# A perceiver layer with experts: the first expert's lead by token block, weight pieces split earlier, and the shared experts' outputs summed in PSUM

### What is the reference?

```python
x = x + xattn(ctx, ctx, layernorm(x))        # softmax(q k^T / sqrt(D)) v, projections 512x512
n = layernorm(x)
x = x + (n @ W1 + causal_conv(n, table) @ W2 + bias)       # depthwise, 21 taps
n = layernorm(x)
ffn = lambda n, w1, w2, w3: (silu(n @ w1.T) * (n @ w3.T)) @ w2.T     # hidden width 1024
logits = n @ router_w.T + expert_bias
rw, sel = top_k(logits, 2); rw = softmax(rw)
out = sum(ffn(n, shared[i]) for i in (0, 1)) + sum(combine[e] * ffn(n, routed[e]) for e in range(8))
x = x + out
```

### Which lines change?

Seven things change together.

1. Weight pieces 0 to 7 (all of expert 0 and two of expert 1) land in the order of a ring of landing buffers and are split before the loop over the experts; before, five pieces were (the fifth and sixth by both engines only partly). Pieces 0 and 1 are loaded before the last group's first transpose, pieces 2 and 3 before its last one, and ScalarE splits pieces 0 to 3 before the attention's last product is done.
2. Hi and lo of a piece in the ring lie in the same tensor, so that expert 0 has one and expert 1 the other.
3. `SPLITS` is set anew: the wide experts split more, the experts with few rows two pieces.
4. The mixing projection takes the last two channel blocks by token block, so that the first block's sum is done first.
5. Each token block's normalised rows are turned into a PSUM bank of its own, and the lead goes by token block (128 columns a matmul instead of 256), with the lo weights ahead of the lo rows.
6. The two shared experts add up in the same PSUM banks, and one combine reads the sum.
7. The expert with 102 rows also takes its second product with its rows as columns, to be turned back later (`turned_out`). The loads of squares and two routing steps come at other places.

```diff
-FIRST = 17
+FIRST = 19
-SPLITS = {0: {1: [(0, 5), (1, 0)], 3: [(1, 1)], 4: [(1, 2)], 5: [(1, 3)], 7: [(1, 4)]},
-          1: {1: [(1, 5)], 2: [(2, 0)], 3: [(2, 1)], 4: [(2, 2)], 5: [(2, 3)], 6: [(2, 4), (2, 5)], 7: [(3, 0)]},
-          2: {2: [(3, 1)], 3: [(3, 2)], 4: [(3, 3)], 5: [(3, 4)], 7: [(3, 5)]},
-          3: {1: [(4, 0)], 2: [(4, 1)], 3: [(4, 2), (4, 3)], 4: [(4, 4), (4, 5)], 6: [(5, 0)]},
-          4: {0: [(5, 1)], 3: [(5, 2)], 4: [(5, 3)], 5: [(5, 4)], 6: [(5, 5)], 7: [(6, 0)]},
-          5: {0: [(6, 1)], 2: [(6, 2)], 3: [(6, 3)], 4: [(6, 4)], 5: [(6, 5), (7, 0)], 7: [(7, 1)]},
-          6: {0: [(7, 2)], 2: [(7, 3)], 7: [(7, 4)]},
+SPLITS = {0: {1: [(1, 1)], 3: [(1, 2)], 4: [(1, 3)], 6: [(1, 4)], 7: [(1, 5)]},
+          1: {0: [(2, 0)], 1: [(2, 1)], 2: [(2, 2)], 3: [(2, 3)], 5: [(2, 4)], 6: [(2, 5), (3, 0)], 7: [(3, 1), (3, 2)]},
+          2: {4: [(3, 3)], 7: [(3, 4)]},
+          3: {0: [(3, 5)], 1: [(4, 0)], 2: [(4, 1)], 3: [(4, 2)], 4: [(4, 3)], 5: [(4, 4)], 6: [(4, 5), (5, 0)],
+              7: [(5, 1), (5, 2)]},
+          4: {4: [(5, 3)], 7: [(5, 4)]},
+          5: {0: [(5, 5)], 1: [(6, 0)], 2: [(6, 1)], 3: [(6, 2)], 4: [(6, 3)], 5: [(6, 4)], 6: [(6, 5), (7, 0)],
+              7: [(7, 1), (7, 2)]},
+          6: {4: [(7, 3)], 7: [(7, 4)]},
...
+        def block_cols(bank):
+            return ps[:, bank, :].rearrange("p (c t) -> p c t", t=P)
...
+        def lands(n):
+            return (n, 0) if n < 4 else ((n - 4) % PIECES, (n - 4) // PIECES + ((n - 4) % PIECES < 4))
...
-                return wh[:, n // PIECES, n % PIECES], wl[:, n // PIECES, n % PIECES]
+                pair = (wh, wl)[n // PIECES]
+                return pair[:, 0, n % PIECES], pair[:, 1, n % PIECES]
...
-        turned_out = [e for e in gathers if tokens[e] <= 3 * P // 4 or tokens[e] > P]
+        turned_out = [e for e in gathers if tokens[e] != P]
...
# SyncE: loads
+                if n == NG - 1:
+                    split_t(NG)
+                    load_piece(0, 0)
+                    load_piece(0, 1)
+                turn(n, 0)
                 if square is not None:
                     load_square(square)
-                turn(n, 0)
...
+            split_n(NG - 1)
+            load_piece(0, 2)
+            load_piece(0, 3)
             turn(NG - 1, 1)
-            split_t(NG)
-            split_n(NG)
-            for k in range(4):
-                load_piece(0, k)
...
# ScalarE
+            act.wait_ge(s_loN, 4 * NG)
+            for k in range(4):
+                split_hi(0, k)
             act.wait_ge(s_PV, 2 * NG)
-            split_hi(0, 0)
...
             for h in range(2):
-                act.wait_ge(s_pe, 19 + h)
-                nc.scalar.activation(xTh[:, 2 * h:2 * h + 2], cols(6)[:, 2 * h:2 * h + 2], ACT.Copy).then_inc(s_xh, 1)
-            split_hi(0, 4)
-            split_hi(0, 5)
+                act.wait_ge(s_pe, 19)
+                nc.scalar.activation(xTh[:, 2 * h:2 * h + 2, 0:P], block_cols(6)[:, 2 * h:2 * h + 2], ACT.Copy)\
+                    .then_inc(s_xh, 1)
+            act.wait_ge(s_pe, 20)
+            nc.scalar.activation(xTh[:, :, P:TOK], block_cols(7), ACT.Copy).then_inc(s_xh, 1)
...
# VectorE
+            for b in range(TB):
+                split_lo(0, b)
+                accumulate(NG - 1, 1, b, final=True)
...
-            split_lo(0, 2, 0, PIECE // 2)
             norm(2 * TB, macc, acc, mixed)
-            split_lo(0, 2, PIECE // 2)
...
-            split_lo(0, 3)
-            V.tensor_copy(t2[:], cols(6)).then_inc(s_ev, 1)
             split_lo(0, 4)
+            for b in range(TB):
+                last = V.tensor_copy(t2[:, :, b * P:(b + 1) * P], block_cols(6 + b))
+            last.then_inc(s_ev, 1)
+            split_lo(0, 5)
+            split_lo(1, 0)
...
-                        else:
+                        elif e >= NS:
                             combine(e - 1)
...
# TensorE
-            for n, c in enumerate((3, 0, 2, 1)):
-                pe.wait_ge(s_hth, n + 1)
-                for b in range(TB):
+            for n, c, b in ((0, 3, 0), (0, 3, 1), (1, 0, 0), (1, 0, 1), (2, 2, 0), (3, 1, 0), (2, 2, 1), (3, 1, 1)):
...
-            transpose_rows(6, acc, s_norm, 2 * TB)
+            for b in range(TB):
+                pe.wait_ge(s_norm, 2 * TB + b + 1)
+                for c in range(DC):
+                    last = nc.tensor.transpose(block_cols(6 + b)[:, c], acc[:, b, c * P:(c + 1) * P], ident[:])
+                last.then_inc(s_pe, 1)
...
             def lead():
-                for m in range(2):
-                    pe.wait_ge(s_whi, 2 * m + 2)
-                    for b in range(2):
-                        for w, xt in ((0, xTh), (0, xTl), (1, xTh)):
...
+                for t in range(TB):
+                    at = slice(t * P, (t + 1) * P)
+                    for m, b in ((0, 0), (0, 1), (1, 0), (1, 1)) if t == 0 else ((0, 0), (1, 0), (0, 1), (1, 1)):
...
+                        for w, xt in ((0, xTh), (1, xTh), (0, xTl)):
...
+                                last = mm(ps[:, b, m * TOK + t * P:m * TOK + (t + 1) * P], w13(0, m, c, b)[w], xt[:, c, at],
+                                          start=(c == 0 and w == 0 and xt is xTh), stop=(c == DC - 1 and xt is xTl))
...
-                                  start=(b == 0 and h is hh and w == 0), stop=(b == HB - 1 and h is hl))
+                                  start=(b == 0 and h is hh and w == 0 and not 0 < e < NS),
+                                  stop=(b == HB - 1 and h is hl and e >= NS - 1))
```

More of the change, by code:

```diff
@@ L76 @@
           9: {4: [(9, 5)]}}
+EARLY = 8
 SC = 1.0 / math.sqrt(D)
@@ L435, in window, with load_piece @@
                     load_n(n + 1, 1 - par)
+                if n == NG - 1:
[3 more added lines that the diff above has]
+                turn(n, 0)
                 if square is not None:
                     load_square(square)
-                turn(n, 0)
+            def load_piece(expert, n):
+                at = lands(n)[0]
+                k = n % PIECES
+                sp.dma_start(landing[at], wexp[expert, :, k * PIECE:(k + 1) * PIECE]).then_inc(s_wraw[at], 16)
             split_t(1)
@@ L448, in _ @@
                     sp.dma_start(x1[:], tok_view(x)).then_inc(s_again, 16)
-                window(n, n % 2, more_t=(n < NG - 2), more_n=(n < NG - 1), square=n // 2 if n < FIRST and n % 2 == 1 else None)
+                window(n, n % 2, more_t=(n < NG - 2), more_n=(n < NG - 1), square=n // 2 if n < FIRST - 2 and n % 2 == 1 else None)
+            split_n(NG - 1)
+            load_piece(0, 2)
+            load_piece(0, 3)
             turn(NG - 1, 1)
-            def load_piece(expert, k):
-                sp.dma_start(landing[k], wexp[expert, :, k * PIECE:(k + 1) * PIECE]).then_inc(s_wraw[k], 16)
-            split_t(NG)
-            split_n(NG)
-            for k in range(4):
-                load_piece(0, k)
[L459 to L466, removed]
+            for n in range(4, 2 * PIECES):
+                if n < 8:
+                    sp.wait_ge(s_wlo, n - 3)
+                elif n == 8:
+                    sp.wait_ge(s_xpl, 2)
+                    sp.wait_ge(s_htl, DC)
+                elif n == 9:
+                    sp.wait_ge(s_norm, 3 * TB)
+                else:
+                    sp.wait_ge(s_wlo, n - PIECES + 1)
+                load_piece(n // PIECES, n)
             sp.wait_ge(s_order, 1)
@@ L471, in _ @@
                 for k in range(PIECES):
-                    sp.wait_ge(s_wlo, PIECES * e - PIECES + k + 1)
-                    load_piece(routed + NS, k)
+                    sp.wait_ge(s_wlo, PIECES * e + k - PIECES + 1)
+                    load_piece(routed + NS, PIECES * e + k)
             for h in range(2):
@@ L602, in _ @@
             for n in range(1, FIRST):
-                window(n, n % 2, square=n - 1)
+                window(n, n % 2, square=n - 2 if 1 < n < FIRST - 1 else None)
             with act.Fori(FIRST // 2, (NG - 4) // 2) as i:
@@ L622, in split_hi @@
                     act.wait_ge(s_H if j < 4 else s_h2, HB * f + (4 if j == 4 else HB))
-                act.wait_ge(s_wraw[k], 16 * e + 16)
-                nc.scalar.activation(slab(n)[0], landing[k], ACT.Copy, scale=WSC).then_inc(s_whi, 1)
+                at, uses = lands(n)
+                act.wait_ge(s_wraw[at], 16 * uses + 16)
+                nc.scalar.activation(slab(n)[0], landing[at], ACT.Copy, scale=WSC).then_inc(s_whi, 1)
+            act.wait_ge(s_loN, 4 * NG)
+            for k in range(4):
+                split_hi(0, k)
             act.wait_ge(s_PV, 2 * NG)
-            split_hi(0, 0)
             for h in range(2):
@@ L630, in _ @@
                 nc.scalar.activation(t1h[:, 2 * h:2 * h + 2], cols(0)[:, 2 * h:2 * h + 2], ACT.Copy).then_inc(s_eva, 1)
-            split_hi(0, 1)
-            split_hi(0, 2)
+            split_hi(0, 4)
             for c in range(DC):
@@ L636, in _ @@
                                      scale=1.0 / WSC).then_inc(s_zh, 1)
```

(80 more changed lines are left out.)

### What does the profiler show before the change?

How to read it: one execution, slowest core, us unless ns; L and a number is a source line. 1 busy time by engine, 2 the same in 40 slices (tenths; PEclk the granted TensorE clock), 3 DMA queues, 4 the chain that set the end, 5 groups by cost and what they waited for, 6 DMA issues and landing times.

```text
span 814.7 us, 14974 instructions
## 1 busy us (share of the span) xinstructions
PE 799.7 (98%) x5710; PEld 477.5 (59%) x5710; DVE 674.0 (83%) x1084; ACT 498.8 (61%) x748; POOL 104.7 (13%) x120
## 2 busy tenths in 40 slices
PE   8999999999999999999999999999999999999997
PEld 7544444444444444444444444457777776878976
DVE  5988888888888878887888787579898988978984
ACT  4856656665666566656655665251666765876863
POOL 0313343334323321100000000000000000000000
PEclk9999999999999999999999999999999999999999
DMA  9998989889998878988888785330839787885810
GB/s 373 263 317 267 288 271 260 263 237 280 272 303 277 268 259 263 248 266 272 272 251 257 225 238 148 88 164 2 316 122 388 271 322 289 312 310 186 334 54 27
DMA packets 124137, 200.01 MB, mean 245 GB/s; under 512 B 106802, under 2 KB 107314, under 8 KB 109108
## 3 DMA queue, kind: packets, MB, share of 16 engines
q1 hardware_dynamic: 123652, 198.54, 75.1%
q10 hardware_dynamic: 432, 0.79, 0.3%
HBM read 173.09 MB, written 0.52 MB: 213 GB/s over the span
## 4 chain that ended last, share of the span: by engine, by line
PE 91%; DVE 4%; ACT 2%; DMA 2%; issue 1%; SPq 0%; DVEq 0%; ACTq 0%
PE ps L1262 30%; PE ps L1234 29%; PE ps L1424 15%; PE ps L1468 5%; PE ps L1451 2%; DMA pTl<-pl 1%; PE ps L1191 1%; ACT wh L624 1%; PE ps L1551 1%; PE ps L1311 1%; PE ps L1459 1%; PE ps L1401 1%; PE ps L1519 1%; PE ps L1297 0%; PE ps L1299 0%
## 5 line engine op out<-in xcount | busy, mean ns | idle before, releaser
L1262 PE MATMUL ps<-cNh,pTh 128*128 128x512 f16 x392 | 148.6, 379 | 1.2 <-DMA pTl<-pl 1.2
L1262 PE MATMUL ps<-cNh,pTl 128*128 128x512 f16 x392 | 148.6, 379 | 0.0
L1262 PE MATMUL ps<-cNl,pTh 128*128 128x512 f16 x392 | 148.6, 379 | 0.0
L534 ACT ACTIVATE alpha<-dm 128x1 f32<-128x1 f32 x56 | 11.4, 203 | 186.3 <-DVE dm L805 186.3
L793 DVE TENSOR_TENSOR cNl<-rawN,cNh 128x1024 f16<-128x1024 f32 x112 | 123.2, 1102 | 0.0
L810 DVE TENSOR_TENSOR pl<-prob,ph 128x896 f16<-128x896 f32 x56 | 61.2, 1093 | 70.5 <-ACT prob L540 70.5
L912 DVE SCALAR_TENSOR_TENSOR wl<-wraw,wh 128x2048 f16<-128x2048 f32 (+1 forms) x53 | 118.6, 2243 | 0.3 <-DVE comb L1069 0.3
L788 DVE TENSOR_TENSOR cTl<-rawT,cTh 128x896 f16<-128x896 f32 x112 | 117.3, 1089 | 0.1
L624 ACT ACTIVATE wh<-wraw 128x2048 f16<-128x2048 f32 x52 | 98.8, 1904 | 11.4 <-PE ps L1262 9.9
L525 ACT ACTIVATE cNh<-rawN 128x1024 f16<-128x1024 f32 x112 | 99.7, 941 | 0.4 <-PE ps L1262 0.4
L521 ACT ACTIVATE cTh<-rawT 128x896 f16<-128x896 f32 x112 | 99.6, 944 | 0.0
(11 more groups left out here) (248 smaller groups left out, 1276.3 us busy)
## 6 DMA issues: line engine op xcount, KB each, us to landing
wraw<-wexp_dram SPq DMA_DIRECT2D x60, 1024.0 KB, 6.0
rawT<-ctx_t_dram SPq DMA_DIRECT2D x28, 1792.0 KB, 7.4
rawN<-ctx_nat_dram SPq DMA_DIRECT2D x28, 1792.0 KB, 11.8
land<-wmats_dram SPq DMA_DIRECT2D x8, 512.0 KB, 12.8
wts<-wmats_dram SPq DMA_DIRECT2D x1, 1024.0 KB, 8.1
pTh<-ph SPq DMA_TRANSPOSE x56, 3.7
pTl<-pl SPq DMA_TRANSPOSE x56, 3.1
wts<-wmats_dram ACTq DMA_DIRECT2D x1, 512.0 KB, 6.9
```

Source lines behind the costliest of these rows:

```text
L1262: last = mm(psO[:, b, :], p[:, t, b * P:(b + 1) * P], k[:, par, t], start=(t == 0 and p is pTh and k is cNh), stop=(t == KT - 1 and p is pTl))
```

### How long did it take before?

| what | value |
|---|---|
| time, median of 3 runs | 815.19 us (814.94 to 816.96) |
| the profiled execution: its own time / its span | 816.47 us / 814.7 us |
| granted TensorE clock, mean | 0.998 of full |
| busy: TensorE / VectorE / ScalarE / GpSimd | 799.7 / 674.0 / 498.8 / 104.7 us |
| chain of waits: TensorE / VectorE / ScalarE / DMA | 91% / 4% / 2% / 2% |
| HBM read | 173.09 MB, 213 GB/s over the span |

### What was expected?

The prediction took TensorE as busy almost throughout the attention, with time to gain at the seam and in small experts that outrun the weight splits: 815.2 - 1.6 - 6.2 + 1.0, about 808.0 us, between 804.0 and 812.5.

### What happened to the run time?

The kernel now needs 0.79% more time.

The changed kernel takes 822.58 us (median of 5 runs, 820.39 to 823.28) beside 815.29 us for the kernel before in the same session: a ratio of 1.0079, with a 95% interval of 1.0066 to 1.0093. It is slower by 0.8%. The profiled execution of it took 822.69 us, its span is 820.9 us; before, the span was 814.7 us, so that 6.2 us are to be found in the two traces.

What follows compares the result with a forecast made beforehand.

Steps and rivals of the forecast that it cites:

- the charge of nothing for the wide experts: Wide experts, now with nine to eleven splits each: no cost counted, under "nothing for the rest".
- the strongest way to the other side: Last transposes held back by 4 us and wide experts starving instead of small ones: 818 us; slower had chance 0.03.
- The small experts: Experts with few tokens, waiting for weight splits: 3.7, 1.35 and 1.2 us, 6.2 us expected to go nearly whole.
- The seam: Between attention and experts: turning the first block early and the projection's new order together save 1.6 us.
- The loads ahead of the last transposes: At the attention's end: loading pieces 2 and 3 just ahead of the last two transposes of probabilities costs 1 us.
- The attention: TensorE is busy almost throughout there, and the change leaves its work as it is.

### Why was the prediction wrong?

Forecast were 808.0 us (804.0 to 812.5), faster; measured were 822.58 us, slower by 0.8%.

**The main cause.** The new table lets two weight pieces be split at the last step of the three wide experts 1, 3 and 5. The second of them takes over the slab of the running expert's own first weight piece, so it can't start before that expert's last first product has ended, and there it is queued ahead of the work that TensorE needs next: on ScalarE a 1.9 us hi split ahead of the last silu, on VectorE two 2.2 us lo splits ahead of the last block's lo part. With this second piece moved by one step, to the first step of the next expert, and everything else as changed, the kernel took 814.76 us, 7.8 us less. With the table alone put into the kernel before, that took 822.97 us instead of 815.91; up to 1.9 us of this is a wait inside expert 1 that the changed kernel doesn't have. Both engines take part: with only the lo splits moved the stretch from expert 0's end to expert 7's start was 4.6 us shorter in the profiled execution, with only the hi splits 4.4, with both 8.0. The median times fell by 5.7, 6.8 and 7.8 us, so the share of each engine stays open. That the slab holds the piece back is shown on ScalarE, which stood idle for 2.01 us with the split at its head until expert 3's product ended; whether a ring with one more slab would do as well no run shows.

**The step that failed** is the charge of nothing for the wide experts. The prediction counted splits and took their place in each engine's order for free: two pieces in a small expert instead of five, two pieces ahead of the loop, 6 us of VectorE time gained. It named wide experts that starve as the strongest way to the other side, but as a matter of too many splits in all, at 818 us. The wide experts, to which the new table gives nine or ten splits each (the prediction said nine to eleven), did not starve: expert 3 takes 26.5 us and expert 5 26.3 us between the same steps before and after. What counts is the place of one piece in the order of two engines, and this could be read from the change itself: piece 20, 32 or 44 goes into the slab of piece 6, 18 or 30, which is the first piece of the expert at whose last step it stands.

**The small experts.** A gain of 6.2 us was forecast, from 3.7 us of waits and 1.35 us of lower clock around the first, and 1.2 us at the second. The waits were read too high: in the trace before TensorE stood idle for 2.6 us in all from 643 to 656 us, and it waited for 0.8 us in the second. The mechanism is there at the first: the wide step behind it is back from 3.97 to 2.62 us, the window from 640 to 656 us has its full clock, and the stretch is 2.6 us shorter although the first small step now begins 3.2 us behind the wide expert's last first product instead of 1.4, so some 4.4 us were removed. At the second, behind the next wide expert, the new waits took more than was won: the stretch is 2.6 us longer. With the second piece later the whole stretch of experts is 3.3 us shorter than before (139.97 against 143.31 us), about half of the forecast 6.2. But with the old table in the changed kernel it is already 1.9 us shorter (141.43 us), so the new table without its misplaced pieces adds some 1.5 us in the profiled executions, and in time the two can't be told apart (814.76 and 815.02 us).

**The seam.** Between the attention and the experts 1.6 us were forecast for the lead by block and the projection's new order; 1.1 us came: from the attention's last product to the first wide step it is 52.33 us instead of 53.40. The lo rows of one block (0.70 us) instead of both (1.30) stand on the path now. The term was sized a little too high.

**The loads ahead of the last transposes.** 1 us was charged for two weight pieces now loaded ahead of the last transposes of probabilities, and no loss shows: in the trace the loads are issued at 519.0 us, the transposes at 525.4, and the attention's last products run on without a gap, 13.60 us for 63 matmuls, as before (13.61).

**The attention.** It was expected to stay as it is, and the profiled execution of the changed kernel ended it 2.4 us later. Four more kernels with the same code there ended it between 1.1 us later and 0.5 us earlier than before, so this is scatter between executions at least in part. With the loads of the square weights put back where they were the changed kernel took 821.40 us and ended the attention 0.6 us later than before, inside that scatter. Whether the moved squares cost anything stays open; it is at most a side matter, as the 7.8 us came back without touching them.

What is left of the forecast 7 us with the second piece moved is some 1.2 us (815.91 to 814.76). The trace of that execution has 3.3 us gained in the experts, against 1.1 us in the attention and 0.4 us in the seam, where TensorE ran at a granted clock of 0.67 from 537 to 541 us and its 46 matmuls of the first projection took 6.85 us instead of 5.20. Of the six profiled executions with the pieces split early one more, that of the changed kernel with the old table, shows this (6.86 us); how often it happens over many executions wasn't measured.

### What carries over to other kernels?

When weight pieces pass through a ring, look up for each one which piece held its slab before, and what frees it: a piece that is freed only by the last product of the running stage must not be queued, on any engine, ahead of the work that ends that stage. A table that balances the number of splits over the stages says nothing of this; the order of the instructions on each engine does. And a prediction that moves work from a starved stage to a busy one should walk through the one step at which the two meet, engine by engine, before it counts microseconds.

### What did the runs show of the hardware?

ScalarE and VectorE keep to their order. Behind expert 3 ScalarE stood idle for 2.01 us with a split at its head that waited for TensorE, and when the product ended at 685.36 us it ran the split for 1.9 us and only then the silu, at 687.20, which had waited for the same event. On VectorE the lo part of the last block, whose inputs were written by 688.5 us, came at 694.1, behind the two splits. The Trainium skill states in "TensorE: Matmul & The Clock Gate", in the table at its head, that the queues of these engines are strictly first in, first out; the trace agrees.

A stall can cost more than its length. Behind expert 5 TensorE waited for 2.7 us for lo parts, and the second product that followed took 2.72 us instead of 1.30, at a granted clock of 0.50 from 741.5 to 744.3 us, the lower of the two levels; behind expert 3, after a longer wait of the same kind (3.0 us), it took 1.46 at a granted clock of 1.00. With the new table alone put into the kernel before it was the other way round, 2.72 us at 0.50 behind expert 3 and 1.45 at 1.00 behind expert 5. The Trainium skill says in "TensorE: Matmul & The Clock Gate", Part 1, that the throttled state is the default and that activity lifts it; that a wait can be followed by the lower level, and that it need not be, is what these rows show.

Where VectorE and GpSimd meet, now the one and now the other is slower. The rows are groups of instructions from 87 to 190 us (count, busy us, mean ns), first before, then changed:

```profile
L788 DVE TENSOR_TENSOR cTl<-rawT,cTh 128x896 f16<-128x896 f32 x22 | 23.0, 1086 | 0.0
L505 POOL TENSOR_SCALAR dtap<-ident,table_sb 128x128 f32<-128x128 f32 x11 | 20.4, 1855 | 59.4 <-PE ps L1234 59.4
```

```profile
L812 DVE TENSOR_TENSOR cTl<-rawT,cTh 128x896 f16<-128x896 f32 x22 | 24.9, 1169 | 0.0
L524 POOL TENSOR_SCALAR dtap<-ident,table_sb 128x128 f32<-128x128 f32 x11 | 6.7, 605 | 80.5 <-PE ps L1260 80.5
```

The same GpSimd instruction took 1855 ns on the mean in the one trace and 605 ns in the other, and where it was the fast one, VectorE's two-input subtraction took 1169 instead of 1086 ns, 0.08 us more each, four of them in a group of 896 keys. In two variants of the changed kernel, with the square loads put back and with the second piece split one step later, the two means were 840 and 1160 ns, and 921 and 1132 ns. In the trace before GpSimd's instruction ran beside the pair of subtractions (from 110.18 and from 110.20 us), in the changed one ahead of it (from 110.92 and from 112.01). No run took either engine's work away, so that the one slows the other is read from these rows and not shown by an experiment. The Trainium skill states in "GPSIMD Engine Reference", section 1, that GpSimd shares its SBUF interfaces with VectorE and contends with VectorE instructions of two SBUF inputs; the rows agree with that, and in them either side can be the slower one.
